# Shared expert with its down products five units behind gate and up, early statistics for the second norm, and feed-forward downs begun by half

## The diff under test

In the shared expert, units and downs form one sequence: step n runs unit n and then down n-5. The splits of w1's second half are taken one per step in steps 2 to 5, the second split of w2 in step 6. The adds into XR follow the downs one step later, and in the last steps each tile's mean and variance are computed into mv1, which the second norm is given. In the feed-forward network the downs wait for the half of hl that they read, have four output buffers (two of them in the gate's, after its last silu), and norms and the small product come one down later each. The diff is cut to its core; the bodies of up and down are those of the loops before.

```diff
@@ -118,10 +118,12 @@
-    def __init__(self, L, tag, ctx, xn, tp, landed=None):
+    def __init__(self, L, tag, ctx, xn, tp, landed=None, mv=None):
...
-        self.stats = L.sb(f"stats_{tag}", [P, NT, 6], ctx=ctx)
-        self.mv = L.sb(f"mv_{tag}", [P, NT, 2], ctx=ctx)
+        self.given = mv is not None
+        self.stats = None if self.given else L.sb(f"stats_{tag}", [P, NT, 6], ctx=ctx)
+        self.mv = mv if self.given else L.sb(f"mv_{tag}", [P, NT, 2], ctx=ctx)
...
-        for c in range(NC):
+        for c in range(0 if self.given else NC):
...
-            dve.wait_ge(self.mv_ready, 2 + 2 * NT + c)
+            dve.wait_ge(self.mv_ready, 2 + (0 if self.given else 2 * NT) + c)
...
-            act.wait_ge(self.mv_ready, 1 + 2 * half * (c + 1))
+            act.wait_ge(self.mv_ready, 1 + (0 if self.given else 2 * half * (c + 1)))
...
+        LAG = JI + 1
+        measured = sem("measured")
...
-                for e in range(ES):
-                    if e:
-                        pe.wait_ge(w1_lo, 2 * KD * (e + 1))
-                    for c in range(NC):
-                        for j in range(JI):
-                            n = e * PC + c * JI + j
-                            x = slice(c * CH, (c + 1) * CH)
...
-                            for m in tern.plan[TILES + n]["turn"]:
-                                tern.turn(pe, m)
-                    pe.wait_ge(w2_lo, e + 1)
-                    for t in range(NT):
-                        n = e * NT + t
-                        pe.wait_ge(a_lo, e * PC + JI * (t // 4 + 1))
-                        wait(pe, summed, n - 1)
...
-                        mm.then_inc(down_done, 1)
+                def up(n):
+                    e, c, j = n // PC, n % PC // JI, n % JI
+                    if n == PC:
+                        pe.wait_ge(w1_lo, 2 * KD * 2)
...
+                def down(n):
+                    e, t = n // NT, n % NT
+                    if t == 0:
+                        pe.wait_ge(w2_lo, e + 1)
+                    pe.wait_ge(a_lo, e * PC + JI * (t // 4 + 1))
+                    wait(pe, summed, n - 1)
...
+                    mm.then_inc(down_done, 1)
+                for n in range(ES * PC + LAG):
+                    if n < ES * PC:
+                        up(n)
+                    if n >= LAG:
+                        down(n - LAG)
+                    if n < ES * PC:
+                        for m in tern.plan[TILES + n]["turn"]:
+                            tern.turn(pe, m)
...
-                split_w1(0)
-                for e in range(ES):
-                    for i in range(PC + 1):
-                        n = e * PC + i
-                        if i < PC:
-                            act.wait_ge(g_done, n + 1)
-                            wait(act, gated, n - 1)
-                            nc.scalar.activation(sg[n % 2][:], g_ps[n % 2][:], ACT.Silu).then_inc(silued, 1)
-                        if i:
...
-                        if i == 1:
-                            split_w2(e)
-                        if i == PC - 3 and e + 1 < ES:
-                            split_w1(e + 1)
...
+                for q in range(2 * KD):
+                    split_w1(0, q)
+                for n in range(ES * PC + 1):
+                    if n < ES * PC:
+                        act.wait_ge(g_done, n + 1)
+                        wait(act, gated, n - 1)
+                        nc.scalar.activation(sg[n % 2][:], g_ps[n % 2][:], ACT.Silu).then_inc(silued, 1)
+                    if n:
...
+                    if n in (1, 6):
+                        split_w2(n // 6)
+                    if 2 <= n < 2 + 2 * KD:
+                        split_w1(1, n - 2)
...
             @block.vector
...
+
+                def split_w2(e):
+                    dve.wait_ge(w2_hi, e + 1)
+                    nc.vector.tensor_sub(w2l[e][:], w2[e][:], w2h[e][:]).then_inc(w2_lo, 1)
                 def lo(m):
                     c, j = m % PC // JI, m % JI
...
-                        dve.wait_ge(summed, NT)
+                    wait(dve, summed, q - NT + 1)
...
-                split_w1(0)
-                for e in range(ES):
-                    for i in range(PC):
-                        n = e * PC + i
+                def add(n):
+                    t = n % NT
+                    dve.wait_ge(down_done, n + 1)
+                    dve.wait_ge(combined, n + 1)
+                    nc.vector.tensor_add(L.XR[:, t, :], d_ps[n % 2][:], L.XR[:, t, :]).then_inc(summed, 1)
+                def measure(t):
+                    dve.wait_ge(summed, NT * (ES - 1) + t + 1)
+                    nc.vector.bn_stats(L.stats1[:, t, :], L.XR[:, t, :]).then_inc(measured, 1)
+                    dve.wait_ge(measured, t + 1)
+                    nc.vector.bn_aggr(L.mv1[:, t, :], L.stats1[:, t, :])
+                for q in range(2 * KD):
+                    split_w1(0, q)
+                for n in range(ES * PC + LAG + 2):
+                    if n < ES * PC:
                         dve.wait_ge(silued, n + 1)
                         dve.wait_ge(u_done, n + 1)
                         wait(dve, a_lo, n - 2)
                         nc.vector.tensor_mul(af[n % 3][:], u_ps[n % 2][:], sg[n % 2][:]).then_inc(gated, 1)
-                        if i:
-                            lo(n - 1)
-                        if i == 1:
-                            dve.wait_ge(w2_hi, e + 1)
-                            nc.vector.tensor_sub(w2l[e][:], w2[e][:], w2h[e][:]).then_inc(w2_lo, 1)
-                        if i == PC - 3 and e + 1 < ES:
-                            split_w1(e + 1)
+                    if 0 <= n - 1 < ES * PC:
+                        lo(n - 1)
+                    if n in (1, 6):
+                        split_w2(n // 6)
+                    if 2 <= n < 2 + 2 * KD:
+                        split_w1(1, n - 2)
+                    if 0 <= n - 1 - LAG < ES * NT:
+                        add(n - 1 - LAG)
+                    if n < ES * PC:
                         for k in tern.plan[TILES + n]["dve"]:
                             tern.dve_step(dve, k)
-                        if n >= 3:
-                            combine(n - 3)
-                    lo(e * PC + PC - 1)
-                    if e == ES - 1:
-                        for q in range(ES * PC - 3, ES * PC):
-                            combine(q)
-                        dve.wait_ge(combined, ES * PC)
-                    for t in range(NT):
-                        n = e * NT + t
-                        dve.wait_ge(down_done, n + 1)
-                        wait(dve, summed, n - NT + 1)
-                        dve.wait_ge(combined, PC * (e + 1) - 3 if e < ES - 1 else ES * PC)
-                        nc.vector.tensor_add(L.XR[:, t, :], d_ps[n % 2][:], L.XR[:, t, :]).then_inc(summed, 1)
+                    if 0 <= n - 3 < ES * PC:
+                        combine(n - 3)
+                    if 0 <= n - 2 - LAG - NT * (ES - 1) < NT:
+                        measure(n - 2 - LAG - NT * (ES - 1))
...
-        d_ps = [L.ps(f"df_ps{i}", [P, D], ctx=ctx) for i in range(2)]
+        d_ps = [L.ps(f"df_ps{i}", [P, D], ctx=ctx)[:] for i in range(2)] + [ps[:, 0:D] for ps in g_ps]
...
-                pe.wait_ge(h_lo, NPC)
+                pe.wait_ge(silued, NPC)
                 for t in range(NT):
-                    wait(pe, summed, t - 1)
+                    pe.wait_ge(h_lo, JH * (t // 4 + 1))
+                    wait(pe, summed, t - 3)
                     x = slice(t * P, (t + 1) * P)
                     for j in range(JH):
-                        nc.tensor.matmul(d_ps[t % 2][:], hh[:, t // 4, j, t % 4 * P:(t % 4 + 1) * P], L.wp[:, j, :], start=(j == 0), stop=False,
+                        nc.tensor.matmul(d_ps[t % 4], hh[:, t // 4, j, t % 4 * P:(t % 4 + 1) * P], L.wp[:, j, :], start=(j == 0), stop=False,
                                          skip_group_check=True)
-                        mm = nc.tensor.matmul(d_ps[t % 2][:], hl[:, j, x], L.wp[:, j, :], start=False,
+                        mm = nc.tensor.matmul(d_ps[t % 4], hl[:, j, x], L.wp[:, j, :], start=False,
                                               stop=(j == JH - 1), skip_group_check=True)
                     mm.then_inc(down_done, 1)
-                    if t == 1:
+                    if t == 2:
                         pe.wait_ge(accd, NPC)
                         pe.wait_ge(inverted, 1)
...
-                    if t == 2:
+                    if t == 3:
...
-                    nc.vector.scalar_tensor_tensor(out=L.XR[:, t, :], in0=d_ps[t % 2][:], scalar=inv[:, t:t + 1],
+                    nc.vector.scalar_tensor_tensor(out=L.XR[:, t, :], in0=d_ps[t % 4], scalar=inv[:, t:t + 1],
                                                    in1=L.XR[:, t, :], op0=ALU.mult, op1=ALU.add).then_inc(summed, 1)
                     if t == 3:
                         dve.wait_ge(vbar_done, 1)
...
-        norm = Norm(L, "1", ctx, xn, tp)
```

(58 more changed lines are left out.)

## The program it belongs to

```
x = x + attention0(xn) + experts(xn)       # experts = routed top-2 of 8 + shared
shared = silu(xn @ w_gate) * (xn @ w_up) @ w_down        # inner width 1024
xn = layernorm(x)
x = x + attention1(xn) + ffn1(xn)
# ffn1, with ternary weights wq:
gate, up = split(xn @ wq_gate_up)                        # inner width 1024 each
h = silu(gate) * up
out = rms_norm(h) @ wq_proj
```

## Where the time went without the edit

| | |
|---|---|
| median of three runs | 712.27 us (710.33 to 715.72) |
| the profiled execution's own time | 709.54 us |
| its span | 707.7 us |
| mean granted TensorE clock | 0.936 |
| busy: PE, DVE, ACT, POOL | 593.9, 494.3, 446.5, 361.4 us |
| shared expert, first gate product to the end of its last block | 423.7 to 516.4 us |
| second norm, to the first projection product | 516.4 to 527.4 us |
| feed-forward downs, first to last product | 576.3 to 598.2 us |

### Profiler output for the unedited kernel

One profiled execution on the slowest core, in us unless ns is written; L12 is line 12 of the kernel. 1 busy time (PEld: TensorE's weight loads), 2 busy tenths in 40 slices (PEclk: granted clock), 3 DMA queues, 4 the chain that ended last, 5 costly groups with the idle time before them and its releaser, 6 DMA issues. The chain is left out here.

```text
span 707.7 us, 13181 instructions
## 1 busy us (share of the span) xinstructions
PE 593.9 (84%) x3766; PEld 526.4 (74%) x3766; DVE 494.3 (70%) x1549; ACT 446.5 (63%) x1240; POOL 361.4 (51%) x309
## 2 busy tenths in 40 slices
PE   3766799999999987689899879798858988899896
PEld 3655698888888886478788757686746878788886
DVE  5665987877777775495565556938665743899996
ACT  3625688888888886676556445404244951799995
POOL 0315245455664650065668665514356875676753
PEclk9668999999999999699999998989989999899999
DMA  8133234224222121444767841100109990023000
GB/s 294 63 137 119 68 94 132 87 90 130 89 83 87 31 99 60 141 128 145 265 202 244 271 128 43 38 16 23 31 1 275 119 156 2 1 46 61 17 16 17
DMA packets 45878, 71.56 MB, mean 101 GB/s; under 512 B 4336, under 2 KB 34928, under 8 KB 45296
## 3 DMA queue, kind: packets, MB, share of 16 engines
q1 hardware_dynamic: 44272, 66.53, 33.1%
q0 software_dynamic: 1536, 4.20, 1.8%
HBM read 51.04 MB, written 15.47 MB: 94 GB/s over the span
## 5 line engine op out<-in xcount | busy, mean ns | idle before, releaser
L1293 POOL TENSOR_TENSOR rw2l<-raw,rw2h 128x1024 fp32r<-128x1024 f32 x23 | 57.9, 2519 | 77.9 <-ACT rw2h L1212 77.8
L1835 POOL TENSOR_TENSOR pn<-ex,rs 128x384 f32<-128x384 f32 x64 | 53.0, 829 | 39.7 <-DVE rs L1770 39.6
L871 POOL TENSOR_TENSOR qt<-qt,bt 64x512 f32<-64x512 f32 x32 | 41.2, 1287 | 53.1 <-DMA bt<-st 51.8
L874 POOL TENSOR_TENSOR ql<-qt,qh 128x512 fp32r<-128x512 f32 x32 | 41.2, 1287 | 48.5 <-ACT qh L821 48.5
L182 PE MATMUL o_ps<-wvh,cxh 128*128 128x256 f32 x128 | 40.9, 319 | 22.0 <-DVE cxl L705 21.7
L182 PEld LDWEIGHTS o_ps<-wvh,cxh 128*128 128x128 f32 x128 | 24.3, 190 | 30.7 <-DVE cxl L705 30.7
L1212 ACT CAST rw2h<-raw 128x1024 fp32r<-128x1024 f32 x23 | 24.1, 1049 | 33.9 <-PE rd_ps L184 25.5
L1720 ACT ACTIVATE ex<-sm,nm 128x256 f32<-128x256 f32 x64 | 33.0, 516 | 16.5 <-DVE nm L1765 16.2
L710 DVE TENSOR_TENSOR ptl<-t_ps,pth 128x384 fp32r<-128x384 f32 x64 | 35.6, 557 | 11.1 <-ACT pth L786 9.3
L1658 PE MATMUL t_ps<-ident,pn 128*128 128x128 f32 x192 | 32.8, 280 | 8.4 <-DVE ptl L1775 7.8
L770 ACT ACTIVATE sm<-sm,least 128x128 f32<-128x128 f32 x64 | 25.7, 402 | 20.8 <-DVE least L686 20.4
(11 more groups left out here) (327 smaller groups left out, 2525.5 us busy)
## 6 DMA issues: line engine op xcount, KB each, us to landing
raw<-in_w SPq DMA_DIRECT2D x23, 512.0 KB, 3.9
raw<-in_w SPq DMA_DIRECT2D x8, 1024.0 KB, 5.3
pk<-in_pairs SPq DMA_DIRECT2D x8, 832.0 KB, 4.6
bt<-st SPq DMA_DIRECT2D x64, 64.0 KB, 2.0
qs<-heads SPq DMA_DIRECT2D x6, 512.0 KB, 17.6
kz<-heads SPq DMA_DIRECT2D x24, 128.0 KB, 11.4
expert_rows<-zero SPq DMA_DIRECT2D x1, 2944.0 KB, 16.9
xg<-expert_rows SPq DMA_DIRECT2D x23, 128.0 KB, 2.9
```

The source lines that it names most:

```text
L871: nc.gpsimd.tensor_add(qt[a % 2][rows, :], qt[a % 2][rows, :], bt[b % 2][rows, :]).then_inc(q_added, 1)
L874: nc.gpsimd.tensor_sub(ql[p % 2][:, j, c * CH:(c + 1) * CH], qt[a % 2][:], qh[p % 2][:, j, c * CH:(c + 1) * CH]).then_inc(q_lo, 1)
L1293: nc.gpsimd.tensor_sub(w2l[i % 3][:], raw2[i % 3][:], w2h[i % 2][:]).then_inc(w2_lo, 1)
L1835: nc.gpsimd.tensor_mul(pn[u % 3][:].rearrange("p (i c) -> p i c", c=P), ex[u % 4][:, 0:LIVE].rearrange("p (i c) -> p i c", c=P), rs[u % 4] ...
```

## A guess before measuring

The prediction took TensorE to set the time, losing it in gaps and the slow clock after them. It summed 11.7 + 5.9 + 0.2 = 17.8 us, from 712.3 to 694.5 us, and predicted 695 us, 8 times in 10 between 688 and 702.

## Timing with the edit

The kernel now needs 2.6% less time.

The changed kernel takes 689.77 us (median of 4 runs, 689.48 to 691.36). The kernel before, on the same chip, has a median of 711.3 us over 4 runs (703.37 to 715.72); the ratio is 0.9743, 95% interval 0.969 to 0.9797, or 18.3 us less. The profiled execution took 691.36 us with a span of 689.6 us.

What follows compares the result with a forecast made beforehand.

Steps and rivals of the forecast that it cites:

- 8.3 us of waits: Shared expert: TensorE's two gaps, waiting for sums into XR before down products, were to go, worth 8.3 us.
- 3.4 us of slow clock: Shared expert: two 4 us stretches from 460 us, granted clock 0.57 and 0.58, were to go, worth 3.4 us.
- 11.7 us: Shared expert: total forecast gain, 8.3 us of waits plus 3.4 us of slow clock.
- both gaps should close: Shared expert: with downs five units behind, TensorE has other units to run, so both waits, 8.3 us, vanish.
- The microsecond or two: Shared expert: w2's second split, earlier in the vector engine's full stretch, was to cost one or two microseconds as short waits.
- Shorter waits of the weight transposes: Shared expert: weight transposes' waits that become shorter may pay for w2's earlier split; no size given.
- 5.9 us: Feed-forward network: waits of 3.1 us for hl and 1.1 us for an output buffer go, plus 1.7 us of slow clock.
- The sums of squares: Feed-forward network: GpSimd's sums must be done by the third down; they ended at 577.4 us, that down near 579.
- 0.2 us: Second norm: moving its statistics into the shared expert's tail brings next to nothing, counted as 0.2 us.
- The way to a slower kernel: Shared expert: vector engine falls further behind, TensorE stops at four units, costing 26 us, 720 us; slower by over 1%: 0.02.

## Afterwards

### Why the prediction held in sum, and where its steps missed

**The main cause.** The kernel is 18.3 us faster by its ratio, 0.9743 (medians 711.3 and 689.8 us), because TensorE no longer stands idle, and then runs at half clock, where all products of one kind had to wait for a vector engine with a backlog. With the feed-forward downs changed and nothing else the ratio was 0.9906, 6.7 us; the rest, about 11.6 us, is put down to the shared expert as the difference, an estimate that the two intervals leave between some 7 and 16 us. The other way round, with the feed-forward downs alone put back, the ratio was 0.9892, 7.6 us, with an interval of 0.9799 to 0.9984 that is too wide to size the parts. That both parts count is shown by the traces: with the feed-forward downs put back their two waits returned, and with them alone changed the waits for sums in the shared expert were still there, 9.2 us.

**The shared expert was to give 8.3 us of waits and 3.4 us of slow clock; near in sum, wrong in both terms.** That 11.7 us were forecast and 11.6 us estimated is chance: a term that was too large and one that was too small made up for each other. The step that failed is "both gaps should close", that is, that TensorE's two waits of the down products for sums into XR would vanish. The wait of the downs for sums fell from 8.3 to 3.4 us in the traces; one of 2.7 us stayed, as w2's split of 2.39 us stands before the first add. With the splits put back to their old places the third down started 29.2 us after the first gate product, against 32.2 to 33.0 us in four traces without that, and the shared expert took 75.4 us in place of 76.8 to 77.7 us. The microsecond or two that the prediction set against the gain for w2's earlier split was thus real in size, though its sum left it out. The wait itself is a poor measure: with the same order it was 3.4, 3.2, 1.9 and 1.8 us in four executions, as a TensorE that is held up before it comes later and waits less. Shorter waits of the weight transposes (5.0 to 2.9 us) gave 2.1 us, which the prediction had named and not counted. All in all the idle time shrank by 7.0 us.

**The slow clock's 3.4 us were mis-sized.** For the stretch behind the long gap the prediction took the mean clock of two stretches of 4 us as loss, though TensorE was still idle for a part of the first, when a slow clock costs nothing. In the kernel before with products that nobody reads put into the 5.2 us gap, the clock stayed at 1.00 and the same work took 2.6 us less: that sets the clock's share apart from that of the gap, in one execution, while the ratio, 0.9957 (0.9911 to 1.0002), does not exclude that nothing was gained. With only the feed-forward part changed, 4.0 of the 6.8 us of slow clock fell inside the wait, and the same work took 18.0 us, between the 16.8 us of the filled gap and the 19.4 us of the kernel before. The compared traces show still more slow clock that went: the shared expert is 13.8 us shorter, 7.0 us of it idle time, 6.8 us the clock. The old trace also had slow stretches near the start, at 444 and at 480 us (mean 0.50, 0.64 and 0.63 in the slowest 4 us of each), of which the new one kept only that at the start; the prediction counted none of them. Part of these 6.8 us is the luck of one execution: the unchanged shared expert took 91.4 us in the kernel before and 86.3 us with only the feed-forward part changed, while four traces with the new order took 76.8 to 77.7 us. By these the new order is worth 8.6 to 14.6 us; the ratios' 11.6 us lie in the middle.

The Trainium skill, "TensorE: Matmul & The Clock Gate", Part 1: The HAM clock gate, says that the throttled clock is the default and that activity releases it, and that how many products run slow varies from run to run. The filled gap agrees, clock 1.00 in place of 0.57 and 0.58, and so do the 91.4 and 86.3 us.

**The feed-forward network was to give 5.9 us: right.** Two waits, 3.1 and 1.1 us, are gone, and the stretch is 6.0 us shorter in the compared traces, 6.7 us by the ratio of the part alone (4.0 to 9.3 us by its interval, 0.9869 to 0.9944). The sums of squares did not hold the norms: they ended at 565.1 us, the third down at 566.7 us. What single executions differ by is slow clock: three traces with the old downs took 56.9, 58.1 and 58.3 us, the longer two with a second slow stretch among the downs, and five with the new ones 49.6 to 50.8 us.

**The statistics were to give 0.2 us: nothing came, and 0.7 us went.** In the old norm they ran beside two casts and a table load of ScalarE, 2.9 us, and the square root had waited for them 0.17 us. With the statistics put back in the norm the stretch from the block's start to the scaling was the same 3.43 us. That ScalarE's chain held the start is shown: with the two casts moved behind the square roots the scaling started 1.6 us sooner. It did not help, as the scaling then ran into GpSimd's subtraction and took 3.44 in place of 2.38 us. The prediction had not counted that the last tile's measuring stands in front of the block's end: the norm began 0.7 us later after the last product.

The Trainium skill, "SBUF — State Buffer", Who interferes with whom, says that a vector instruction in a mode that takes both ports, which tensor_scalar can enter, and a GpSimd instruction shut each other out for a whole instruction. The trace agrees: four scalings (tensor_scalar) took 1.44 us where GpSimd ran short copies, and 3.44 us where it ran a subtraction of 2.34 us; the one scaling that met it took 2.47 us, the median of all is 0.41 us.

**The way to a slower kernel did not come.** The vector engine might have fallen further behind and stopped TensorE at four units. It did stay full from 432 to 472 us, but TensorE had a down of 1.4 us to run beside each unit of 2.7 us, and the clock was 1.00 from 432 us to the norm.

### What to carry to other kernels

Where one engine has a backlog and the next stage needs its last result, move other work of the waiting engine into the gap: the gap and the slow clock behind it count once each, and the slow clock only from where work starts again. Before moving work off an engine in front of a join, look at which engine arrives there last; here three microseconds of statistics were worth nothing, since casts and a table load of another engine took as long. Judge a change of an engine with a backlog by when its result comes, not by how long the other engine waits for it. Size such a change by several executions: one trace of the old kernel was 5 us slower in untouched code than another.

### What the runs showed of the hardware

All counts are over the eight profiled executions of this case. The same wait of 3.32 us before the shared expert's first gate product was followed by a slow clock in six of eight (0.50 to 0.68 in the slowest 4 us behind it), and by 1.00 in two. In the old order of the shared expert a wait of 2.46 us was followed by 0.63 once and by 1.00 twice, one of 2.2 us by 0.64, and one of 3.1 us before the second half's third down by a slow clock once in three; in the new order one of six waits of 2.6 to 2.9 us was (0.64), and the only one of 3.7 us. Yet the wait of 2.6 us before the first feed-forward gate product was followed by a slow clock in seven of eight, and the 3.1 us before the first of the old feed-forward downs in three of three. After the waits of 5.2 and 6.2 us and those of 6.8 to 7.4 us of the norm the clock was slow every time. So a wait of 2.2 to 3.7 us brings a slow stretch in some executions and not in others, and waits of the same length differ by their place; what else decides is open.

A second fact concerns two engines: a scaling of 128x256 on the vector engine, 0.41 us by itself, took 2.47 us when GpSimd's subtraction of 2.34 us ran at the same time. Moving work so that it starts sooner can thus bring it beside work that stops it.
